# More transposes moved from TensorE to the DMA crossbar in a fused attention and feed-forward layer

**Profiler page.** How to read it: one execution, slowest core, us unless ns; L and a number is a source line. 1 busy time by engine, 2 the same in 40 slices (tenths; PEclk the granted TensorE clock), 3 DMA queues, 4 the chain that set the end, 5 groups by cost and what they waited for, 6 DMA issues and landing times.

```text
span 469.9 us, 7610 instructions; the slowest of 8 cores (467.4 to 469.9 us)
## 1 busy us (share of the span) xinstructions
PE 456.2 (97%) x2374; PEld 221.9 (47%) x2374; DVE 211.5 (45%) x432; ACT 155.9 (33%) x334; POOL 91.2 (19%) x78
## 2 busy tenths in 40 slices
PE   4999999999989999999999999999999999999996
PEld 1344875555444444444444444444444444444442
DVE  3539978777874434311547682202423223223111
ACT  3554668557740112322314322223312022122001
POOL 0001320208933541220020020200000320200220
PEclk9899999999999999999999999999999999999999
DMA  7997599940128667350197479610220821511611
GB/s 182 320 341 250 169 301 303 198 153 2 25 40 233 197 224 185 110 155 2 23 224 194 137 161 184 144 45 1 41 57 13 182 85 24 129 46 40 132 76 46
DMA packets 68838, 63.12 MB, mean 134 GB/s; under 512 B 57376, under 2 KB 57504, under 8 KB 68032
## 3 DMA queue, kind: packets, MB, share of 16 engines
q1 hardware_dynamic: 63904, 44.22, 37.2%
q0 software_dynamic: 4896, 18.42, 12.9%
HBM read 42.76 MB, written 8.39 MB: 109 GB/s over the span
## 4 chain that ended last, share of the span: by engine, by line
PE 90%; POOL 5%; DMA 2%; issue 1%; DVE 1%; ACT 0%; SPq 0%; DVEq 0%; ACTq 0%; POOLq 0%
PE bank L517 23%; PE bank L480 22%; PE bank L549 12%; PE bank L541 12%; PE bank L467 11%; PE bank L377 6%; POOL xn L893 2%; POOL xn L896 2%; DMA xn<-wqk 2%; PE bank L439 1%; PE bank L395 1%; PE bank L415 1%; PE bank L497 1%; PE bank L525 0%; PE bank L487 0%
## 5 line engine op out<-in xcount | busy, mean ns | idle before, releaser
L480 PE MATMUL bank<-xnT,qT 128*128 128x512 bf16 (+1 forms) x528 | 116.4, 369 | 1.8 <-ACT pr L607 1.4
L703 DVE TENSOR_REDUCE negm<-bank 128x1 f32<-128x512 f32 (+1 forms) x72 | 47.5, 660 | 125.8 <-PE bank L480 109.7
L607 ACT ACTIVATE pr<-bank,negm 128x512 bf16<-128x512 f32 (+1 forms) x72 | 47.8, 664 | 143.3 <-DVE negm L703 143.1
L517 PE MATMUL bank<-xn,xs 128*128 128x512 bf16 x400 | 91.7, 379 | 0.0
L480 PEld LDWEIGHTS bank<-xnT,qT 128*128 128x128 bf16 x528 | 51.3, 98 | 59.4 <-issue 2.4
L517 PEld LDWEIGHTS bank<-xn,xs 128*128 128x128 bf16 x400 | 39.2, 98 | 46.1
L541 PE MATMUL bank<-weff,xnT 128*128 128x512 bf16 x256 | 60.3, 379 | 0.0
L467 PE MATMUL bank<-xnT,m_sb 128*128 128x512 bf16 (+1 forms) x320 | 57.9, 336 | 0.2 <-issue 0.2
L903 POOL DMA_DIRECT2D out<-xr x15 | 8.6, 571 | 237.0 <-DVE xr L753 237.0
L753 DVE TENSOR_TENSOR xr<-bank,xr 128x512 f32<-128x512 f32 x32 | 22.1, 691 | 71.0 <-PE bank L549 58.7
L467 PEld LDWEIGHTS bank<-xnT,m_sb 128*128 128x128 bf16 x320 | 30.8, 98 | 23.5 <-issue 0.7
(11 more groups left out here) (83 smaller groups left out, 385.6 us busy)
## 6 DMA issues: line engine op xcount, KB each, us to landing
xnT<-xall SPq DMA_DIRECT2D x18, 512.0 KB, 6.8
xr<-xown POOLq DMA_DIRECT2D x16, 512.0 KB, 3.9
out<-xr POOLq DMA_DIRECT2D x15, 512.0 KB, 3.9
xs<-xall SPq DMA_DIRECT2D x14, 512.0 KB, 7.2
xn<-wqk SPq DMA_DIRECT2D x8, 512.0 KB, 11.1
xnT<-wqk SPq DMA_DIRECT2D x8, 512.0 KB, 18.1
xn<-wker SPq DMA_DIRECT2D x4, 1024.0 KB, 14.2
wv_sb<-wvT POOLq DMA_DIRECT2D x2, 1024.0 KB, 16.7
```

Of the source, the lines that this page charges most:

```text
L480: mm = t.matmul(ps_s[n % 2][:, 0:w], q_of(p)[:, cc * 512 + (p % 4) * 128:cc * 512 + (p % 4 + 1) * 128], tokens_T[:, b, cc, 0:w], start=(cc ...
L517: mm = t.matmul(ps_px[h][:, :], prob[:, k * 128:(k + 1) * 128], xn[:, L * C + h * 512:L * C + (h + 1) * 512], start=(L == 0), stop=(last a ...
L607: s.activation(out=pr[n % 8][:, 0:w], in_=ps_s[n % 2][:, 0:w], func=AF.Exp, bias=negm[p % 2][:, b:b + 1], scale=1.0, accum_out=lsum[p % 2] ...
L703: v.reduce_max(negm[p % 2][:, b:b + 1], ps_s[n % 2][:, 0:w], axis=AX.X, negate=True).then_inc(v_mx, 1)
```

**Timings so far.**

| | before |
|---|---|
| median of 3 runs | 473.06 us (471.28 to 539.92) |
| profiled execution, time / span of its slowest core | 471.47 us / 469.9 us |
| TensorE matmul busy | 456.2 us (97%) |
| VectorE busy | 211.5 us (45%) |
| ScalarE busy | 155.9 us (33%) |
| GpSimd busy | 91.2 us (19%) |
| hardware DMA queue, share of 16 engines | 37.2% |
| chain that ended last, share on TensorE | 90% |
| VectorE multiply of a chunk of P by alpha (L726), mean | 390 ns, 52 times |

**Computes.**

```python
xn = _layernorm(x)                                  # x: (4, 4096, 1024) float32
q, k, v = xn @ Wq.T, xn @ Wk.T, xn @ Wv.T           # per sequence
qk = where(causal, q @ k.T * C**-0.5, -inf)
attn = softmax(qk) @ v
w = simulate_quantize_int4(kernel)                  # scale = max|kernel| / 7, round, clip to -8..7
ffn = xn @ w + bias + (xn @ a) @ b
return x + attn + ffn
```

**Patch.** Own tiles 4 to 7 join the tiles whose P is turned by DMA, into a ring of four 512-column slots made of the two `ptb` buffers and the memory of the eight diagonals; token tiles 14 and 15 and the sums of own tile 3 are turned by DMA as well. The lists of all engines are reordered from there to own tile 7; in VectorE's the pieces of the rounding (`qd`) stand between other steps.

```diff
-TILES_TURNED = 16
-SUMS_TURNED = (4, 5, 6, 7, 8, 9, 10, 11, 12, 13, 14)
-PROB_TURNED = 8
+TILES_TURNED = 14
+SUMS_TURNED = (3, 4, 5, 6, 7, 8, 9, 10, 11, 12, 13, 14)
+PROB_TURNED = 4
+EARLY_RING = 8
...
 TENSOR_ORDER
-q17 q18 xt12 q19 xt13 q20 pt2 q21 q22 xt14 q23 xt15 t3.0 s4.0 s4.1 t3.1 x3.0 s4.2 gm0 x3.1 s5.0 s5.1
-pt3 t4.0 s5.2 t4.1 x4.0 t4.2 x4.1 x4.2 s6.0 s6.1 t5.0 s6.2 t5.1 x5.0 t5.2 x5.1 x5.2 s6.3 s7.0 s7.1
-f0.0 w0.0 f0.1 w0.1 f1.0 w1.0 f1.1 w1.1 f2.0 w2.0 f2.1 w2.1 t6.0 s7.2 f3.0 w3.0 f3.1 w3.1 f4.0 w4.0
-f4.1 w4.1 t6.1 x6.0 t6.2 x6.1 s7.3 t6.3 x6.2 x6.3 f5.0 w5.0 f5.1 w5.1 t7.0 f6.0 t7.1 x7.0 t7.2 x7.1
-t7.3 x7.2 x7.3 w6.0 f6.1 w6.1 q24 q25 q26 q27 q28 q29 q30 q31 f7.0 s8.0 s8.1 w7.0 s8.2 s8.3 f7.1
+q17 q18 xt12 q19 xt13 q20 pt2 q21 q22 q23 t3.0 s4.0 s4.1 t3.1 x3.0 s4.2 x3.1 gm0 s5.0 s5.1 s5.2 s6.0
+x4.0 x4.1 x4.2 s6.1 s6.2 x5.0 s6.3 s7.0 x5.1 x5.2 s7.1 x6.0 s7.2 f0.0 w0.0 f0.1 w0.1 f1.0 w1.0 f1.1
+w1.1 f2.0 w2.0 f2.1 w2.1 x6.1 f3.0 w3.0 f3.1 w3.1 f4.0 w4.0 f4.1 w4.1 s7.3 x6.2 x6.3 f5.0 w5.0 f5.1
+w5.1 f6.0 f6.1 x7.0 x7.1 x7.2 x7.3 w6.0 w6.1 q24 q25 q26 q27 q28 q29 q30 q31 f7.0 s8.0 s8.1 w7.0
...
 VECTOR_ORDER
-mx3.1 pt0 al3 st6.1 pt1 dg3 lt3 nm12 st7.0 sc3 st7.1 sc4 pt2 nm14 sc5 st8.0 sc6 st8.1 sc7 mx4.0 gs0
-mx4.1 ga0 mx4.2 al4 mx5.0 dg4 lt4 pt3 mx5.1 qd0 mx5.2 qd1 al5 qd2 mx6.0 dg5 qd3 lt5 qd4 mx6.1 qd5
-mx6.2 qd6 mx6.3 al6 mx7.0 qd7 dg6 lt6 mx7.1 nm16 nm17 w0.0 w0.1 st9.0 w1.0 w1.1 st9.1 w2.0 w2.1 nm18
...
+mx3.1 pt0 al3 st6.1 pt1 dg3 lt3 nm12 st7.0 sc3 st7.1 sc4 pt2 nm14 sc5 st8.0 sc6 st8.1 mx4.0 sc7
+mx4.1 gs0 mx4.2 al4 ga0 mx5.0 ap4.0 lt4 ap4.1 mx5.1 ap4.2 qd0 mx5.2 al5 mx6.0 qd1 ap5.0 lt5 qd2
+ap5.1 mx6.1 ap5.2 qd3 mx6.2 qd4 mx6.3 al6 qd5 ap6.0 lt6 qd6 ap6.1 mx7.0 ap6.2 qd7 ap6.3 mx7.1 nm16
+mx7.2 nm17 w0.0 w0.1 w1.0 w1.1 st9.0 st9.1 nm18 nm19 w2.0 w2.1 w3.0 w3.1 st10.0 w4.0 w4.1 st10.1
...
 SYNC_ORDER
-ld0 ld1 ld2 ld3 ld4 ld5 ld6 ld7 ld8 ld9 ld10 ld11 ld12 ld13 ld14 ld15 ld16 ld17 pd4 pd5 ld18 xd16
-ld19 xd17 ld20 xd18 ld21 xd19 xd20 ld22 xd21 ld23 pd6 pd7 xd22 xd23 td8.0 td8.1 td8.2 ld24 ld25
+ld0 ld1 ld2 ld3 ld4 ld5 ld6 ld7 ld8 ld9 ld10 ld11 ld12 ld13 ld14 ld15 ld16 ld17 xd14 xd15 pd3 td4.0
+td4.1 td4.2 td5.0 pd4 td5.1 td5.2 td6.0 pd5 td6.1 td6.2 td6.3 ld18 xd16 ld19 xd17 ld20 xd18 ld21
+xd19 xd20 ld22 xd21 ld23 pd6 td7.0 td7.1 td7.2 td7.3 pd7 xd22 xd23 td8.0 td8.1 td8.2 ld24 ld25 td8.3
...
+def early_use(n):
+    k = n - CH0[PROB_TURNED]
+    return k % 4, k // 4 + 1
...
-    diag = [sb(f"diag{i}", [128, 128], BF16) for i in range(8)]
+    diag_all = sb("diag", [128, 1024], BF16)
+    diag = [diag_all[:, i * 128:(i + 1) * 128] for i in range(8)]
...
+    pte = ptb + [diag_all[:, i * 512:(i + 1) * 512] for i in range(2)]
+    def prob_home(n):
+        return ptd[n % 8] if n >= CH0[EARLY_RING] else pte[early_use(n)[0]]
...
             elif kind == "td":
                 y.wait_ge(v_ap, n + 1 - CH0[PROB_TURNED])
                 if n == CH0[PROB_TURNED]:
+                    y.wait_ge(t_c, n)
+                if n == CH0[EARLY_RING]:
                     normalised(y, 23)
-                if n - 8 >= CH0[PROB_TURNED]:
-                    y.wait_ge(t_c, n - 7)
+                if i < EARLY_RING:
+                    slot = early_use(n)[0]
+                    landed = d_te[slot]
+                    if n - 4 >= CH0[PROB_TURNED]:
+                        y.wait_ge(t_c, n - 3)
+                else:
+                    landed = d_tp[n % 8]
+                    if n - 8 >= CH0[EARLY_RING]:
+                        y.wait_ge(t_c, n - 7)
```

More of the change, by code:

```diff
@@ new lines @@
+w1.1 f2.0 w2.0 f2.1 w2.1 x6.1 f3.0 w3.0 f3.1 w3.1 f4.0 w4.0 f4.1 w4.1 s7.3 x6.2 x6.3 f5.0 w5.0 f5.1
+w5.1 f6.0 f6.1 x7.0 x7.1 x7.2 x7.3 w6.0 w6.1 q24 q25 q26 q27 q28 q29 q30 q31 f7.0 s8.0 s8.1 w7.0
+s8.2 s8.3 f7.1 s8.4 s9.0 s9.1 w7.1 f8.0 s9.2 x8.0 s9.3 x8.1 s9.4 x8.2 x8.3 x8.4 s10.0 s10.1 f8.1
+s10.2 x9.0 s10.3 x9.1 s10.4 x9.2 x9.3 s10.5 x9.4 w8.0 w8.1 s11.0 s11.1 f9.0 x10.0 x10.1 x10.2 s11.2
+s11.3 x10.3 s11.4 s11.5 x10.4 x10.5 w9.0 f9.1 w9.1 q32 q33 q34 q35 q36 q37 q38 q39 x11.0 s12.0 s12.1
@@ new lines @@
+x11.1 s12.2 s12.3 x11.2 s12.4 x11.3 s12.5 x11.4 s12.6 x11.5 s13.0 s13.1 f10.0 w10.0 s13.2 x12.0
+s13.3 x12.1 s13.4 x12.2 x12.3 s13.5 x12.4 s13.6 x12.5 x12.6 f10.1 w10.1 f11.0 w11.0 f11.1 w11.1
+s14.0 s14.1 x13.0 s14.2 s14.3 x13.1 s14.4 x13.2 x13.3 s14.5 x13.4 s14.6 s14.7 x13.5 x13.6 f12.0
+w12.0 f12.1 w12.1 s15.0 s15.1 x14.0 s15.2 s15.3 x14.1 s15.4 x14.2 x14.3 s15.5 x14.4 s15.6 s15.7
+x14.5 x14.6 x14.7 f13.0 w13.0 f13.1 w13.1 f14.0 f14.1 x15.0 x15.1 w14.0 w14.1 x15.2 x15.3 x15.4
+x15.5 x15.6 x15.7 f15.0 pt15 f15.1 w15.0 w15.1
@@ L109 @@
 e0.0 q12 xt6 q13 q14 xt7 al0 q15 ln5 xt8 e1.0 t0.0 al1 xt9 e2.0 px0 t1.0 al2 xt10 e2.1 e3.0 xt11
[L110 to L117, removed]
+t2.0 px1 e3.1 t2.1 al3 q16 ln6 px2 q17 q18 xt12 q19 xt13 ln7 q20 q21 q22 q23 t3.0 ln8 e4.0 t3.1 e4.1
+e4.2 px3 al4 e5.0 qa0 e5.1 qa1 al5 e5.2 e6.0 qa2 px4 qa3 e6.1 qa4 e6.2 qa5 e6.3 al6 qa6 px5 qa7 e7.0
+e7.1 e7.2 ln9 ln10 e7.3 px6 al7 px7 q24 q25 ln11 q26 q27 q28 q29 q30 q31 e8.0 e8.1 e8.2 e8.3 e8.4
+al8 e9.0 e9.1 e9.2 e9.3 e9.4 ln12 al9 px8 e10.0 e10.1 ln13 e10.2 e10.3 e10.4 ln14 e10.5 px9 al10
+ln15 e11.0 e11.1 e11.2 e11.3 e11.4 e11.5 al11 px10 q32 q33 q34 q35 q36 q37 q38 q39 e12.0 e12.1 e12.2
+e12.3 e12.4 e12.5 e12.6 al12 px11 e13.0 e13.1 e13.2 e13.3 e13.4 e13.5 e13.6 al13 px12 e14.0 e14.1
+e14.2 e14.3 e14.4 e14.5 e14.6 e14.7 al14 px13 e15.0 e15.1 e15.2 e15.3 e15.4 e15.5 e15.6 e15.7 al15
+px14 px15
 """
@@ L123 @@
 st5.0 al0 nm8 st5.1 sc0 dg0 lt0 mx1.0 nm10 al1 mx2.0 dg1 lt1 mx2.1 sc1 al2 sc2 dg2 mx3.0 lt2 st6.0
-mx3.1 pt0 al3 st6.1 pt1 dg3 lt3 nm12 st7.0 sc3 st7.1 sc4 pt2 nm14 sc5 st8.0 sc6 st8.1 sc7 mx4.0 gs0
-mx4.1 ga0 mx4.2 al4 mx5.0 dg4 lt4 pt3 mx5.1 qd0 mx5.2 qd1 al5 qd2 mx6.0 dg5 qd3 lt5 qd4 mx6.1 qd5
-mx6.2 qd6 mx6.3 al6 mx7.0 qd7 dg6 lt6 mx7.1 nm16 nm17 w0.0 w0.1 st9.0 w1.0 w1.1 st9.1 w2.0 w2.1 nm18
-nm19 mx7.2 w3.0 st10.0 w3.1 st10.1 w4.0 w4.1 nm20 mx7.3 nm21 al7 dg7 lt7 w5.0 w5.1 st11.0 st11.1
@@ new lines @@
+mx4.1 gs0 mx4.2 al4 ga0 mx5.0 ap4.0 lt4 ap4.1 mx5.1 ap4.2 qd0 mx5.2 al5 mx6.0 qd1 ap5.0 lt5 qd2
+ap5.1 mx6.1 ap5.2 qd3 mx6.2 qd4 mx6.3 al6 qd5 ap6.0 lt6 qd6 ap6.1 mx7.0 ap6.2 qd7 ap6.3 mx7.1 nm16
+mx7.2 nm17 w0.0 w0.1 w1.0 w1.1 st9.0 st9.1 nm18 nm19 w2.0 w2.1 w3.0 w3.1 st10.0 w4.0 w4.1 st10.1
+mx7.3 nm20 al7 nm21 ap7.0 lt7 ap7.1 w5.0 ap7.2 ap7.3 w5.1 w6.0 w6.1 st11.0 st11.1 nm22 nm23 mx8.0
+mx8.1 w7.0 mx8.2 mx8.3 mx8.4 al8 ap8.0 lt8 ap8.1 mx9.0 ap8.2 mx9.1 ap8.3 w7.1 ap8.4 mx9.2 mx9.3
+st12.0 mx9.4 st12.1 al9 st13.0 ap9.0 lt9 ap9.1 mx10.0 ap9.2 nm24 ap9.3 mx10.1 ap9.4 nm25 st13.1
@@ new lines @@
+mx10.2 nm26 mx10.3 nm27 mx10.4 st14.0 st14.1 mx10.5 st15.0 al10 nm28 st15.1 ap10.0 w8.0 ap10.1 w8.1
+ap10.2 nm29 ap10.3 nm30 ap10.4 nm31 ap10.5 lt10 mx11.0 mx11.1 mx11.2 mx11.3 mx11.4 mx11.5 al11
+ap11.0 lt11 ap11.1 ap11.2 w9.0 ap11.3 ap11.4 ap11.5 w9.1 mx12.0 mx12.1 mx12.2 mx12.3 mx12.4 mx12.5
+mx12.6 al12 ap12.0 lt12 ap12.1 mx13.0 ap12.2 ap12.3 mx13.1 ap12.4 ap12.5 ap12.6 w10.0 mx13.2 mx13.3
+mx13.4 mx13.5 mx13.6 al13 ap13.0 lt13 ap13.1 ap13.2 ap13.3 ap13.4 ap13.5 w10.1 ap13.6 w11.0 w11.1
+mx14.0 mx14.1 mx14.2 mx14.3 mx14.4 mx14.5 mx14.6 mx14.7 al14 ap14.0 lt14 ap14.1 ap14.2 ap14.3 ap14.4
@@ L139 @@
+ap14.5 ap14.6 ap14.7 w12.0 w12.1 mx15.0 mx15.1 mx15.2 mx15.3 mx15.4 mx15.5 mx15.6 mx15.7 al15 ap15.0
+lt15 ap15.1 ap15.2 ap15.3 ap15.4 ap15.5 ap15.6 ap15.7 w13.0 w13.1 w14.0 w14.1 pt15 w15.0 w15.1
 """
 SYNC_ORDER = """
-ld0 ld1 ld2 ld3 ld4 ld5 ld6 ld7 ld8 ld9 ld10 ld11 ld12 ld13 ld14 ld15 ld16 ld17 pd4 pd5 ld18 xd16
-ld19 xd17 ld20 xd18 ld21 xd19 xd20 ld22 xd21 ld23 pd6 pd7 xd22 xd23 td8.0 td8.1 td8.2 ld24 ld25
-td8.3 ld26 td8.4 ld27 td9.0 pd8 td9.1 td9.2 ld28 td9.3 td9.4 ld29 ld30 ld31 pd9 td10.0 td10.1 td10.2
+ld0 ld1 ld2 ld3 ld4 ld5 ld6 ld7 ld8 ld9 ld10 ld11 ld12 ld13 ld14 ld15 ld16 ld17 xd14 xd15 pd3 td4.0
@@ L145 @@
+td4.1 td4.2 td5.0 pd4 td5.1 td5.2 td6.0 pd5 td6.1 td6.2 td6.3 ld18 xd16 ld19 xd17 ld20 xd18 ld21
+xd19 xd20 ld22 xd21 ld23 pd6 td7.0 td7.1 td7.2 td7.3 pd7 xd22 xd23 td8.0 td8.1 td8.2 ld24 ld25 td8.3
+ld26 td8.4 ld27 td9.0 pd8 td9.1 td9.2 ld28 td9.3 td9.4 ld29 ld30 ld31 pd9 td10.0 td10.1 td10.2
 td10.3 td10.4 xd24 td10.5 xd25 xd26 xd27 xd28 xd29 xd30 xd31 td11.0 td11.1 pd10 td11.2 td11.3 td11.4
@@ L156, in ring_use @@
 def ring_use(n):
-    return (n - CH0[min(PROB_TURNED, NQ)]) // 8 + 1
+    return (n - CH0[EARLY_RING]) // 8 + 1
+def early_use(n):
+    k = n - CH0[PROB_TURNED]
+    return k % 4, k // 4 + 1
 def steps(text):
@@ L320, in build_nc @@
     d_tp = [sem(f"d_tp{i}") for i in range(8)]
+    d_te = [sem(f"d_te{i}") for i in range(4)]
     v_ap = sem("v_ap")
@@ L337, in prob_turned @@
     def prob_turned(engine, n):
-        if n >= CH0[PROB_TURNED]:
+        if n >= CH0[EARLY_RING]:
             engine.wait_ge(d_tp[n % 8], 16 * ring_use(n))
+        elif n >= CH0[PROB_TURNED]:
+            slot, use = early_use(n)
+            engine.wait_ge(d_te[slot], 16 * use)
         else:
@@ L509, in tensor_program @@
                     prob_turned(t, n)
```

(12 more changed lines are left out.)

**Outcome.** Slower: a run takes 1.5% more time than it did.

The changed kernel takes 479.21 us, median of 4 runs (478.74 to 480.93), beside 472.38 us for the kernel before; the ratio is 1.0146 (95% interval 1.0117 to 1.0174). It is slower by about 7 us, where 4 us less were predicted, and outside the range given. Of the four runs of the kernel before one was slow (539.92 us): it is in the median and not in the ratio.

What follows compares the result with a forecast made beforehand. Bound by TensorE: 2.9 us (52 blocks of P), 0.45 us (transposes of tile 3's sums) and 0.9 us (token tiles 14 and 15), together 4.2 us; net about 4 us off about 472 us gives 468 us, range 464.5 to 474.5.

Steps and rivals of the forecast that it cites:

- TensorE is the bound, and 4.2 us of its stream go away: On TensorE, own tiles 4 to 7, tile 3's sums and token tiles 14 and 15: removed work shortens the kernel, 4.2 us.
- Counting from start to start instead of by a block's duration: TensorE's blocks of P: four cost 0.22 us to the next product's start, not 0.39 us; 52 blocks are 2.9 us.
- A chunk comes 2.5 us later, and one to four other products cover it: Chunks of P: multiply and crossbar transpose add 2.5 us to landing; products between, some 1.7 us each, cover most.
- The strongest way to the other side: Four slots, one issuing queue: six of 14 chunks expose 2.5 us, 15 us against 4.2 gained, 483 us; over 2% slower 0.10.
- VectorE trades 14 diagonals for 14 multiplies, about even: On VectorE, for the 14 chunks of P: 14 multiplies replace 14 diagonals at about even cost.
- TensorE's wait of 1.42 us on the exponentials, ahead of the first feed-forward product, comes back in about the same size: TensorE up to the first feed-forward product, VectorE tight: the 1.42 us lost returns at other steps, about the same size.

**Why the prediction was wrong.**

The main cause of the slowdown is one wait: the products of own tile 7 wait for the DMA transpose of its first chunk of P, which stands in SyncE's single queue behind two 512 KB loads and other transposes, 8.7 us on the slowest core and 1.5 us on the luckiest. On the slowest core the chunk was ready 6.1 us before SyncE issued its transpose, and the transpose landed 7.8 us after that. With most of these waits TensorE's granted clock falls, and 16 products take 5.4 us on that core in place of 3.6 us. With tile 7's multiplies made earlier and its four transposes put ahead of the loads, the kernel took 0.9976 times the kernel before (0.9949 to 1.0003), against 1.0146 as changed; the 1.7% between them, some 8 us, is what that wait and its low clock cost. Making the multiplies earlier alone gave 1.0156, and putting the two loads alone behind the transposes 1.0072; in that run the transposes of two token tiles and of tile 6's sums still stood ahead of tile 7's, and its first chunk was ready 3.5 to 4.3 us before its issue on every core. So the queue is what is shown. Whether the full reordering of the queue would do without the earlier multiplies is open; as an estimate it would on the slowest core of the changed kernel, where the chunk was ready 5.5 us before TensorE was free for it, against the 2.5 us of a median landing.

- *TensorE is the bound, and 4.2 us of its stream go away.* Right. From the first feed-forward product to the next projection 1.7 us of work went, as counted, once nothing waited there (61.4 us, against 66.5 us less the 3.5 us of steps moved out of it); 2.5 us went ahead of it. With the tile 7 wait mended and GpSimd's rounding left out, the whole reordered stretch was 4.2 us shorter than in the kernel before without that rounding (126.7 against 130.9 us, least delayed cores). Counting from start to start instead of by a block's duration was the right reading.
- *A chunk comes 2.5 us later, and one to four other products cover it.* This is the step that failed. The 2.5 us were the median of 52 transposes, 42 of which stand behind the last load in SyncE's list. Tile 7's stood behind loads and transposes that the same change had left ahead of them; the first was issued 6.1 us after it was ready and landed in 7.8 us, and the products ahead of tile 7's could not cover such a chain. The distance that counts is from the products back past the landing, the queue and the multiply, to the alpha. The trace of the kernel before already had this case: there two transposes of P that were issued right behind two and three loads (236.15 and 238.66 on the slowest core) landed in 9.2 and 8.3 us, and in 6.3 to 9.9 us over the eight cores, which the median hides; one behind a single load (255.09) took 3.7 us.

```profile
235.07 0.99 SPq L811 DMA_DIRECT2D xnT<-xall  x2
236.15 1.81 SPq L843 DMA_TRANSPOSE xs<-pr  x1
238.02 0.56 SPq L811 DMA_DIRECT2D xnT<-xall  x1
238.66 1.27 SPq L843 DMA_TRANSPOSE xs<-pr  x1
```

```profile
DMA to landing us min/median/max: 8.3/8.7/9.2
```

- *The strongest way to the other side.* It had four slots and one queue serialise the chain, and six chunks expose 2.5 us each. The queue was named rightly; the slots did not hold tile 7 up, since the products that free them were done by 178.1 us on the slowest core and its first transpose was issued at 189.68. It was one chunk at 8.7 us, and nothing of it entered the sum. That the slowest of eight cores counts, and that the landing differed over the cores, was left out.
- *VectorE trades 14 diagonals for 14 multiplies, about even.* Wrong in size. Ahead of the first feed-forward product ten diagonals took 3.0 us on core 1; ten multiplies took 9.5 us, up to 2.43 us each, because they fall beside GpSimd's rounding and bias addition. With the rounding left out they took 0.28 to 0.36 us each.
- *TensorE's wait of 1.42 us on the exponentials, ahead of the first feed-forward product, comes back in about the same size.* Wrong in size, for the same reason: 4.9 us in place of 2.3 us, so 2.7 us of the 4.2 us removed are given back there. With the tile 7 wait mended the kernel could not be told from the kernel before (0.9976, interval 0.9949 to 1.0003); with GpSimd's rounding left out as well it took 0.9899 times the kernel before, and the kernel before without the rounding 0.9964. That the waits are GpSimd's doing is shown by the trace; how much of the time it is worth is only bounded (2.5 to 3.1 us by the kernels' times, whose intervals overlap).

**What to carry to other kernels.**

When work moves from a compute engine to a DMA queue that also issues loads, take its latency from its place in that queue, not from the median landing: look in the trace for transfers that stood in such a place, list what is issued just ahead of it, and put the small urgent transfers ahead of the bulk ones, after making sure that their input is ready by then. Check a swap of one small VectorE operation for another by what GpSimd does at that moment, not by mean durations. On a kernel of many cores look at the wait on every core, since the slowest one is the time.

**What the runs showed of the hardware.**

- A transposing DMA of 128x512 bf16 landed in 4.3 to 7.8 us with two 512 KB loads and three other transposes issued just ahead of it, and in 2.4 to 3.8 us ahead of all of these, on the same core number of two kernels; over the eight cores the slowest of the four took 4.1 to 7.8 us in the first kernel and 3.7 to 5.9 us in the second. With only the loads moved behind, it still took 4.3 to 7.5 us. In the kernel before two transposes right behind two and three loads took 6.3 to 9.9 us.
- A 128x512 bf16 multiply on VectorE took 0.34 us alone and up to 2.43 us beside GpSimd, its end 0.14 to 0.15 us behind the end of GpSimd's operation in each of the long ones.
- A wait did not settle by its length alone whether the granted clock fell: 16 products took 3.61 us behind a wait of 3.62 us on one core, and 6.51 us behind a wait of 2.96 us on a core of another kernel. What else decides it was not tried.
